# Expert layer: the fifth product of each inner bank cut to 64 rows, and two banks' issued side by side

### What does this kernel compute?

```python
z = 2.0 * buf
z = z * jax.lax.rsqrt(jnp.mean(z * z, axis=-1, keepdims=True) + EPS)
z = z * norm_w[:, None, :]
gu = jnp.einsum('ecd,ehd->ech', z, w13)          # 192 -> 2 x 512
g, u = jnp.split(gu, 2, axis=-1)
y = buf + ALPHA * jnp.einsum('ech,edh->ecd', jax.nn.silu(g) * u, w2)
```

### Which lines change?

The fifth product now takes 64 partitions: the lower ones for the banks `c` = 0 and 2, the upper ones for 1 and 3. For each two banks the 16 whole products come first, and then the four half products, lower and upper in turn. For this, VectorE writes the low part of `zz` chunk 2 to a fourth chunk, so that chunk 2 keeps the high part, and makes the low weights of values 128 to 191 twice, on the lower partitions from chunk 1 and on the upper ones from chunk 2, each with 64 partitions. The counts of `wl_in` go from 3 to 4 for each expert.

```diff
-    zz = [sb(f"zz{s}", [P, 3, GS], F32R) for s in range(2)]
+    zz = [sb(f"zz{s}", [P, 4, GS], F32R) for s in range(2)]
...
             if g == 0:
-                pe.wait_ge(wl_in, (2 * ep + p) * 3 + 3)
-            for c in range(CH):
-                pe.wait_ge(g_free, (ep * PG + m) * CH + c + 1)
+                pe.wait_ge(wl_in, (2 * ep + p) * 4 + 4)
+            terms = [(w13h, 0, 0), (w13h, 1, 1), (w13h, 2, 3), (w13l, 0, 0)]
+            for c in range(0, CH, 2):
+                for cc in (c, c + 1):
+                    pe.wait_ge(g_free, (ep * PG + m) * CH + cc + 1)
+                    for j in range(2):
+                        cols = slice(j * HID + cc * P, j * HID + (cc + 1) * P)
+                        for x, (w, k, kz) in enumerate(terms):
+                            nc.tensor.matmul(psG[cc][:, j, :], w[p][:, k, cols], zz[m % 2][:, kz, :],
+                                             start=(x == 0 and j == 0), stop=False, skip_group_check=True)
+
                 for j in range(2):
-                    cols = slice(j * HID + c * P, j * HID + (c + 1) * P)
-                    terms = [(w13h, 0), (w13h, 1), (w13h, 2), (w13l, 0), (w13l, 1)]
-                    for x, (w, k) in enumerate(terms):
-                        last = nc.tensor.matmul(psG[c][:, j, :], w[p][:, k, cols], zz[m % 2][:, k, :],
-                                                start=(x == 0), stop=(x == 4))
-                last.then_inc(g_full, 1)
+                    for cc, rows, kz in ((c, slice(0, 64), 1), (c + 1, slice(64, P), 2)):
+                        cols = slice(j * HID + cc * P, j * HID + (cc + 1) * P)
+                        last = nc.tensor.matmul(psG[cc][:, j, :], w13l[p][rows, 1, cols], zz[m % 2][rows, kz, :],
+                                                start=False, stop=True, skip_group_check=True)
+                        if j == 1:
+                            last.then_inc(g_full, 1)
...
-            if lo is None:
-                return
+            rows = (slice(0, P), slice(0, 64), slice(64, P), slice(0, P))[x]
+            if x == 2:
+                lo = w13l[p][:, 1, :]
             dve.wait_ge(wh_in, (2 * ep + p) * 4 + x + 1)
-            nc.vector.scalar_tensor_tensor(out=lo, in0=raw, scalar=scale, in1=hi.bitcast(F32), op0=ALU.mult,
-                                           op1=ALU.subtract).then_inc(wl_in, 1)
+            nc.vector.scalar_tensor_tensor(out=lo[rows], in0=raw[rows], scalar=scale if x == 3 else scale[rows],
+                                           in1=hi[rows].bitcast(F32), op0=ALU.mult, op1=ALU.subtract).then_inc(wl_in, 1)
...
-            for rows, k in ((slice(64, P), 1), (slice(0, P), 2)):
-                last = nc.vector.tensor_tensor(zz[m % 2][rows, k, :], psT[rows, k, :],
+            for rows, k, to in ((slice(64, P), 1, 1), (slice(0, P), 2, 3)):
+                last = nc.vector.tensor_tensor(zz[m % 2][rows, to, :], psT[rows, k, :],
                                                zz[m % 2][rows, k, :].bitcast(F32), ALU.subtract)
```

More of the change, by code:

```diff
@@ L1803, in weights @@
             if not (isinstance(ep, int) and ep == 0):
-                sp.wait_ge(wl_in, 3 * (2 * ep + p) - 3)
+                sp.wait_ge(wl_in, 4 * (2 * ep + p) - 4)
             sp.dma_start(w13r[p][:, :, :], w13[bass.ds(2 * ep + p, 1)].rearrange("a p k n -> (a p) k n")).then_inc(w_in[p], 16)
@@ L1927, in group @@
                 act.wait_ge(g_full, (ep * PG + m - 1) * CH)
-            nc.scalar.activation(zz[m % 2][:, :, :], psT[:, 0:3, :], ACT.Copy).then_inc(zh_in, 1)
+            nc.scalar.activation(zz[m % 2][:, 0:3, :], psT[:, 0:3, :], ACT.Copy).then_inc(zh_in, 1)
         def high(ep, m, c):
@@ L1989, in scale_of @@
             if not (isinstance(ep, int) and ep == 0):
-                dve.wait_ge(wl_in, 3 * e - 3)
+                dve.wait_ge(wl_in, 4 * e - 4)
             nc.vector.tensor_copy((nwp, nwq)[p][:, :, :], nws[:, :, bass.ds(e, 1)]).then_inc(nwp_in, 1)
```

### What did one profiled run look like?

How to read it: one execution, slowest core, us unless ns; L and a number is a source line. 1 busy time by engine, 2 the same in 40 slices (tenths; PEclk the granted TensorE clock), 3 DMA queues, 4 the chain that set the end, 5 groups by cost and what they waited for, 6 DMA issues and landing times.

```text
span 1446.9 us, 24114 instructions
## 1 busy us (share of the span) xinstructions
PE 1314.0 (91%) x8496; PEld 1092.2 (75%) x8496; DVE 914.9 (63%) x1607; ACT 807.4 (56%) x1215; POOL 282.2 (20%) x310
## 2 busy tenths in 40 slices
PE   7989999999999999999999999997965999999990
PEld 7979847876884887588588758853545999999990
DVE  7336645854874586378458737828754777677763
ACT  6635475457446555654754565453534666666654
POOL 0000000130030013002200300121134444344433
PEclk9989989999999999999999999998666999999995
DMA  7822002012111201110120111012105454555336
GB/s 261 217 38 43 23 20 62 0 46 56 36 41 29 51 14 44 47 44 8 58 51 18 44 43 34 4 39 59 56 23 189 103 110 89 111 109 116 62 43 185
DMA packets 84816, 95.08 MB, mean 66 GB/s; under 512 B 24061, under 2 KB 67765, under 8 KB 83722
## 3 DMA queue, kind: packets, MB, share of 16 engines
q1 hardware_dynamic: 68874, 78.17, 19.6%
q0 software_dynamic: 15200, 15.41, 6.6%
q10 hardware_dynamic: 672, 0.61, 0.2%
HBM read 46.21 MB, written 28.85 MB: 52 GB/s over the span
## 4 chain that ended last, share of the span: by engine, by line
PE 74%; DVE 12%; ACT 6%; issue 4%; SPq 2%; DMA 1%; DVEq 0%; POOL 0%; ACTq 0%; POOLq 0%
PE tokacc L1216 33%; PE psG L1866 13%; PE side L1332 4%; PE psY L1876 4%; PE pair L1304 3%; ACT pr L1092 3%; DVE mx L711 3%; PE pair L1345 2%; PE psY L1880 2%; PE tokacc L1277 2%; SPq L464 2%; PE psT L1851 2%; PE pair L1238 2%; DVE early L530 2%; DVE den L577 1%
## 5 line engine op out<-in xcount | busy, mean ns | idle before, releaser
L1216 PE MATMUL tokacc<-wk,early 128*128 128x192 f32 x3456 | 598.9, 331 | 11.9 <-ACT early L1027 10.3
L1216 PEld LDWEIGHTS tokacc<-wk,early 128*128 128x128 f32 x3456 | 562.2, 191 | 48.6 <-issue 34.5
L711 DVE TENSOR_REDUCE mx<-pair 128x2 f32<-128x1024 f32 x168 | 198.0, 1218 | 69.1 <-PE pair L1304 65.8
L1016 ACT ACTIVATE early<-early,fb 128x1024 int32<-128x1024 f32 x96 | 109.7, 1144 | 165.6 <-PE tokacc L1216 165.6
L1092 ACT ACTIVATE pr<-pair 128x1024 f32<-128x1024 f32 x168 | 161.4, 1044 | 64.8 <-PE pair L1345 64.7
L530 DVE SCALAR_TENSOR_TENSOR early<-early,fb 128x1024 f32<-128x1024 f32 x96 | 122.8, 1279 | 115.6 <-ACT early L1016 114.9
L1866 PE MATMUL psG<-zz,w13h 128*128 128x256 f32 x960 | 169.4, 284 | 0.0
L2102 POOL DMA_INDIRECT token_sums<-ysb,zin x80 | 129.2, 1615 | 182.9 <-DVE ysb L2021 126.0
L1027 ACT ACTIVATE early<-early 128x1024 f32<-128x1024 f32 x112 | 113.6, 1014 | 60.8 <-DVE early L547 60.7
L1866 PEld LDWEIGHTS psG<-zz,w13h 128*128 128x128 f32 x960 | 136.8, 190 | 0.0
L1866 PE MATMUL psG<-zz,w13l 128*128 128x256 f32 x640 | 128.3, 282 | 0.0
(11 more groups left out here) (250 smaller groups left out, 1640.7 us busy)
## 6 DMA issues: line engine op xcount, KB each, us to landing
early<-in_x SPq DMA_DIRECT2D x16, 512.0 KB, 3.7
slot_rows<-pr SPq DMA_DIRECT2D x4, 1940.0 KB, 22.5
zin<-slot_rows SPq DMA_DIRECT2D x40, 194.0 KB, 2.4
early<-in_w SPq DMA_DIRECT2D x4, 1536.0 KB, 7.0
w13r<-in_w SPq DMA_DIRECT2D x4, 1536.0 KB, 7.6
wk<-in_wtok SPq DMA_DIRECT2D x9, 576.0 KB, 10.3
qx<-high SPq DMA_DIRECT2D x160, 32.0 KB, 2.0
kx<-high SPq DMA_DIRECT2D x160, 32.0 KB, 2.0
```

Of the source, the lines that this page charges most:

```text
L711: nc.vector.tensor_reduce(mx[x][:, t, k:k + n + 1:n], p[:, :, :], AX.X, ALU.max, negate=True).then_inc(left[place(i, unit(i, ("a", u)))[0] ...
L1016: nc.scalar.activation(feat[:, a, :].bitcast(I32), xt[:, c:c + 2, :].rearrange("p c n -> p (c n)"), ACT.Copy, scale=fb[:, f:f + 1]).then_i ...
L1216: last = nc.tensor.matmul(tokacc[:, t, 0:D], feat[:, slot % RING_F, m * SEQ + t * P:m * SEQ + (t + 1) * P], wk[:, kt, :], start=(slot == 0 ...
```

### How long did it take before?

| | before |
|---|---|
| median of three runs | 1452.41 us (1443.7 to 1452.99) |
| profiled execution: own time, span | 1448.74 us, 1446.9 us |
| TensorE matmul busy | 1314.0 us (91%), 8496 matmuls |
| weight load busy | 1092.2 us (75%) |
| VectorE, ScalarE busy | 914.9 us (63%), 807.4 us (56%) |
| products into `psG`, high and low weights | 960 of mean 284 ns, 640 of mean 282 ns |
| granted TensorE clock, mean | 0.949 |

### What did the forecast say?

TensorE was taken to bound the expert layer. Two banks cost 0.24 + 0.22 + 0.17 = 0.63 us instead of 0.475 us, 0.155 us more 80 times, 12.4 us, plus about 1 us at the start: 1465 us, range 1450 to 1477 us.

### Did it help?

Run time went up by 0.98%.

| | before | after |
|---|---|---|
| median | 1452.7 us (1443.7 to 1454.34, 4 runs) | 1464.47 us (1463.2 to 1469.4, 4 runs) |
| profiled execution: own time, span | 1448.74 us, 1446.9 us | 1463.85 us, 1462.0 us |
| TensorE matmul busy, matmuls | 1314.0 us, 8496 | 1329.0 us, 8496 |
| weight load busy | 1092.2 us | 1083.3 us |

The kernel is slower by a ratio of 1.0098, with a 95% interval of 1.0057 to 1.0139: 11.8 us between the medians.

A forecast was written before the change was run, and what follows sets the result against it.

The forecast's parts named there:

- TensorE sets the end of the expert layer: Expert layer: the chain of waits runs through TensorE, one group every 7.69 us, so its time per group counts 40 times.
- Halves on lower and upper partitions overlap: Half products of each two banks: two share one slot of about 0.12 us, so four take 0.24 us.
- A change of tile height costs a pause on both sides: Attention's weight loads stop 0.23 us before halves and 0.25 us behind them; the expert layer's halves would pay too.
- attention's own waits or mixed types: Rival: these cause attention's pauses, halves simply overlap, time falls 19 us to 1433 us; faster by over 1% had 0.09.
- The size of the pauses: Around four halves of two banks: 0.17 us on entry (taken from 0.15 to 0.19 us) and 0.22 us behind.
- About 1 us at the start for VectorE's added weight operation: Start of the expert layer: the added weight operation was to cost about 1 us.

### Why was the prediction right, and which of its terms were not?

The kernel is slower because TensorE, which sets the pace of the whole expert layer, loses 0.42 us each time it goes from 128-row tiles to 64-row tiles and back, and the change makes it do so 80 times for only four half products each time. Four whole products of 0.119 us (0.475 us) gave way to four halves that cost 0.64 us, of which only 0.22 us are the halves themselves. A group of 256 rows takes about 0.30 us more, 40 times, or 12 us; the medians differ by 11.8 us.

**TensorE sets the end of the expert layer: held.** Its clock was full and it had work without a break in 270 us of the layer, before and after. A group took 7.69 us before and 8.00 us after; over the layer the mean difference of about 0.30 us times 40 groups gives 12 us.

**Halves on lower and upper partitions overlap: held.** A lower and an upper half start at the same time, and a pair takes one slot of 0.11 us; the prediction had 0.12 us. With all halves on the lower partitions the four took 0.67 us to the next whole product in place of 0.44 us, and the kernel 1480.5 us. The Trainium skill, "TensorEngine Tiling (Array Packing)", section "Tiling Modes", says that tiles run loads and matmuls independently of each other; the traces agree for these two row halves.

**A change of tile height costs a pause on both sides: held, and the runs settle whose pause it is.** The prediction read it from attention, where weight loads stopped for about a quarter of a microsecond on either side of a half-height group, and it left open that attention's own waits or mixed types did that. With the new order kept and only the four tiles made whole again, the kernel took 1451.68 us, that of before (1.0002, 0.9975 to 1.0030), so neither the order nor the shared end of two banks is the cause. With all eight halves of a group in one run, and so one change and back less in each group, the group took 7.56 us and not 8.00 us: 0.44 us for one change and back. The Trainium skill, "TensorEngine Tiling (Array Packing)", section "Tiling Modes", states that switching the tiling mode drains TensorE. The traces agree in that the weight loads stop at each change, for 0.14 and 0.13 us; that the array runs empty there, no row shows.

**The size of the pauses: held as a sum, not in its places.** Predicted were 0.17 us before the halves and 0.22 us behind them, 0.39 us in all. Each of the two changes costs about 0.20 us, and about half of that falls behind the first matmuls of the new height. Into the halves: 0.09 us before the first pair (0.21 us from the last whole start, where 0.12 us is usual) and 0.11 us between the first pair and the second (0.22 us, where 0.11 us is usual in a run of eight). Back to whole products: about 0.1 us before the first of them (0.22 us behind the second pair) and 0.10 us inside the first three (0.63 us, where 0.52 us is usual). The 0.17 us was chosen from 0.15 to 0.19 us, for which no row stood, and came out somewhat low for the change to halves as a whole. The 0.22 us came from taking two streams of 512 columns as 0.21 us and calling that twice a 256-column product; twice the prediction's own 0.119 us is 0.24 us, which would have left 0.20 us, nearer to what was measured.

**About 1 us at the start for VectorE's added weight operation: missed.** The first steps of the layer took the same 3.41 us before and after; in the trace after the change VectorE's three operations for the low weights end at 1098.24 us, and TensorE waits for the first group's rows until 1103.60 us.

**Left out of the sum: the end of the layer.** The products of the last two banks end together, and the last group's second layer is done 5.65 us after the last inner product and not 4.79 us. About 0.5 us of these 0.9 us reached the end of the kernel, in place of the 1 us that was put at the start. That the forecast of 1465 us (1465.8 us by its own terms) fell so close to the 1464.5 us measured is luck: misses of up to 1 us cancel in it, and the interval of the ratio, 1.0057 to 1.0139, leaves room from 8 to 20 us. The largest of the chances, 0.52, stood on slower by over 1%; the ratio of 1.0098 lies just below that, and its interval on both sides of it.

### What carries over to other kernels?

Half-height matmuls in pairs save time only in runs long enough to pay for the change of tile height. With the numbers of this kernel, a half in a pair saves 0.119 - 0.055 = 0.064 us and one change there and back costs 0.42 us. So four in a run lose 0.165 us, six would still lose about 0.04 us, and eight should gain about 0.09 us. With all eight half products of a group in one run a group did take about 0.1 us less than before the change, but the kernel took 1451.8 us (ratio 0.9997, 0.9972 to 1.0023): in its profiled execution a later end of the layer (3.0 us) and one wait for rows (1.3 us) ate up the gain. Before such a change, look in the trace for any place where whole and half tiles already meet, and read the start-to-start times there. The idle time of the weight loader points at such a place but is not the price (0.27 us idle here for each change and back, against 0.42 us lost), and the busy share of matmuls shows none of it.

### What did the runs show of the hardware?

The price of a change of tile height falls on both sides of the first matmuls of the new height. In the changed kernel two pairs of halves start 0.22 us apart when they are the first two behind a change, and in a run of four pairs the later ones follow every 0.11 us. The whole products behind the halves show the same: the first three took 0.63 us in place of 0.52 us, in the changed kernel and with all halves on the lower partitions (0.62 us), while they took 0.52 us behind whole tiles in the same order. (The first three behind the transposes take 0.60 us in every one of these kernels, the one before included, without a change of height.)

And the price does not hang on how many halves stand between. To the next whole product eight in turn took 0.66 us, four in turn 0.44 us and four on the same partitions 0.67 us. When the 0.119 us of a whole product are counted for each pair, or for each half that runs alone, 0.18, 0.20 and 0.19 us remain.
